# Hyperbolic attention: the asymptotic distance taken in two halves of 512 columns, each releasing its own bank of the norm sums

## The chip, the cores and the metric

The kernel is one program on one core of a Trainium2 chip. It runs a whole small hybrid network (two kinds of mixture layers, four attention variants, residual sums and layer norms) in one launch. The metric is the time of one execution in device microseconds (us), the median of several runs. The engines are named as the profile names them: PE (TensorE), DVE (VectorE), ACT (ScalarE), POOL (GpSimd) and SP (SyncE).

## The reference, cut to what matters

The network works on x of 8 x 512 x 128. Eight layers follow each other, and each adds its result to x after a layer norm. The change touches only the fifth, the hyperbolic attention with 16 heads of 8 channels and a causal mask:

```
qn = jnp.sum(q * q, axis=-1)
kn = jnp.sum(k * k, axis=-1)
qk = jnp.einsum('bhnd,bhmd->bhnm', q, k)
diff_sq = jnp.maximum(qn[..., :, None] - 2.0 * qk + kn[..., None, :], 0.0)
ed = jnp.sqrt(diff_sq + EPS)
ns = qn[..., :, None] + kn[..., None, :]
...
dist_asymp = 0.693 + jnp.log(ed + EPS) + c * ns * 0.25
dist_standard = ed * jnp.sqrt(1.0 + c * ns)
dist = jnp.where(ed < 0.1, dist_taylor, jnp.where(ed > 2.0, dist_asymp, dist_standard))
scores = -beta * dist
...
attn = jax.nn.softmax(scores, axis=-1)
return jnp.einsum('bhnm,bhmd->bhnd', attn, v)
```

For every pair of a query and a key there are two numbers made by matmuls, the squared distance and the sum of the two norms ns. From them come an asymptotic distance (for pairs over 2 apart) and a standard one, of which one is picked.

## The kernel before

The layers run one after the other, each in a block of its own that all engines enter and leave together. The hyperbolic layer is `hyperbolic_fast`. It cuts all pairs of a query and a key (the causal half, packed) into 144 units of 128 x 1024 values; 18 units make a batch entry, 4.5 units a group of four heads. A unit t passes through five engines' queues in this way (t is the loop variable of each engine's program, and each engine executes its queue strictly in the order in which it is written):

- PE `score(t)` (L1605) writes the squared distances of unit t into one of two double banks, `e_ps`. PE `add_norms(t)` (L1620) writes the norm sums into `n_ps`. There is only one `n_ps`, of two banks of 512 columns. A unit fills the first bank from its first piece list (`pieces(t)`, half 0) and the second from half 1: 4 matmuls into each (16 in every ninth bank). So `add_norms(t)` must wait until unit t-1's sums have been read by both their readers, ACT (`log_u_done`) and DVE (`asym_done`).
- ACT takes four passes per unit over 1024 columns: L1750 the log of the squared distance (`log_e2`), L1756 the log of 1 + c ns (`log_u`), which reads `n_ps` and so waits for `add_norms(t)`, L1760 an exp for unit t-1, L1764 the exp of the score for unit t-2.
- POOL adds the two logs in place (L1810, "the sum"), which gives the standard distance's log.
- DVE, in each turn t of its loop: `mark_near(t + 1)` (L1870) reads `e_ps` and marks the near pairs; L1896 computes the asymptotic distance of unit t from `n_ps` and `log_e2` into `dist`; L1901 `copy_predicated` overwrites the near pairs of unit t-1 in `dist` by the standard distance, from two tiles in SBUF.
- Between units lie jobs for later heads and batch entries. In a group job (`("group", b, g)`, 32 in all) PE projects queries and keys into an `e_ps` bank, ACT copies them (L1733), and DVE splits them into halves of 512 columns (L1859 and L1863), ahead of `mark_near`. Where a unit has a job, PE runs `add_norms(t)` ahead of `score(t + 1)`; otherwise behind it. POOL prepares the next entry's norms in small steps after the sums of most units (L1786 to L1797).

A turn's L1896 is what frees `n_ps` last, since it follows L1756 of the same unit in time.

Of the kernel before, what the change touches and what calls it, by code (L numbers as in the profile page):

```python
# [7 lines left out]
ALU = mybir.AluOpType  # L8
# [7 lines left out]
B, T, C = 8, 512, 128  # L16
# [1391 lines left out]
def hyperbolic_fast(nc, X, XT, K, W, saved, flag):  # L1408

    with ExitStack() as ctx:  # L1410
# [7 lines left out]
        DIST, SUMS = 8, 3  # L1418
# [9 lines left out]
        half_curve, falloff, inverse, cap, caps = (s.sb(n, [P, 1]) for n in ("half_curve", "falloff", "inverse", "cap", "caps"))  # L1428
# [6 lines left out]
        log_e2 = s.sb("log_e2", [P, 2, 2 * T])  # L1435
        near = s.sb("near", [P, 3, 2 * T], BF16)
        log_u = s.sb("log_u", [P, SUMS, 2 * T])
        dist = s.sb("dist", [P, DIST, 2 * T])
# [5 lines left out]
        e_ps, n_ps = s.ps("e_ps", [P, 2, 2 * T]), s.ps("n_ps", [P, 2 * T])  # L1444
# [111 lines left out]
        def _(pe):  # L1556
# [40 lines left out]
            def keys_of(tile, h, kind, k, x):  # L1597
                if kind == "own":
                    return tile[:, (h + x) // 2, k, x % 2 * P:(x % 2 + 1) * P]
                return tile[:, h // 2 + x, k, HALF:HALF + P]  # L1600

            def queries(kind, k):
                return slice(k * P + HALF, T) if kind == "own" else slice(k * P, k * P + HALF)
# [16 lines left out]
            def add_norms(t):  # L1620
                if t >= 1:
                    pe.wait_ge(log_u_done, t)
                    pe.wait_ge(asym_done, t)
                for G, kind, k, x, cols in pieces(t):
                    b, g = divmod(G, GROUPS)
                    nc.tensor.matmul(n_ps[:, cols], keys_of(nk, g * PER, kind, k, x), nq_plain[:, b % 2, queries(kind, k)], start=True, stop=False)  # L1626
                    hidden = n_ps[:, cols.start:cols.start + HALF]
                    if kind == "own":
                        ins = nc.tensor.matmul(hidden, (far_turned, far)[x % 2][:], ident[:, HALF:P], start=False, stop=True)
                    else:  # L1630
                        ins = nc.tensor.matmul(hidden, far_pair[:], ident[:, 0:HALF], start=False, stop=True)  # L1631
                ins.then_inc(summed_n, 1)
# [69 lines left out]
        def _(act):  # L1702
# [40 lines left out]
            for t in range(END):  # L1743
                if t < UNITS:
                    n = slots["unit", t]
                    act.wait_ge(near_marked, t + 1)
                    if t >= 2:
                        act.wait_ge(sum_done, t - 1)
                        act.wait_ge(asym_done, t - 1)
                    nc.scalar.activation(log_e2[:, t % 2], e_ps[:, n % 2], ACT.Ln, scale=float(np.exp(LN4)), bias=log_bias).then_inc(log_e2_done, 1)  # L1750
                    for key in after.get(t, ()):
                        job(key)
                    act.wait_ge(summed_n, t + 1)
                    if t >= SUMS:
                        act.wait_ge(picked, t - SUMS + 1)
                    nc.scalar.activation(log_u[:, t % SUMS], n_ps[:], ACT.Ln, scale=params[:, 0:1], bias=one).then_inc(log_u_done, 1)  # L1756
                if 1 <= t <= UNITS:
                    act.wait_ge(sum_done, t)
                    a = log_u[:, (t - 1) % SUMS]
                    nc.scalar.activation(a, a, ACT.Exp, scale=0.5, bias=near_bias).then_inc(near_done, 1)  # L1760
                if 2 <= t <= UNITS + 1:
                    act.wait_ge(picked, t - 1)
                    a = dist[:, (t - 2) % DIST]
                    nc.scalar.activation(a, a, ACT.Exp, scale=falloff[:], bias=lift).then_inc(weighed, 1)  # L1764
                G = group_done(t, 3)
                if G is not None:
                    act.wait_ge(whole, G + 1)
                    if G >= 1:
                        act.wait_ge(spread_done, G)
                    nc.scalar.activation(o_sb[:], o_ps[:], ACT.Copy).then_inc(o_copied, 1)  # L1770
                b = batch_done(t, 6)
                if b is not None:
                    act.wait_ge(turned, b + 1)
                    nc.scalar.activation(OT[:], m_ps[:], ACT.Copy).then_inc(out_copied, 1)
# [45 lines left out]
        def _(dve):  # L1820
# [66 lines left out]
            for t in range(END):  # L1887
# [4 lines left out]
                if t < UNITS:  # L1892
                    dve.wait_ge(log_u_done, t + 1)
                    if t >= DIST:
                        dve.wait_ge(whole, groups_of(t - DIST)[-1] + 1)
                    nc.vector.scalar_tensor_tensor(dist[:, t % DIST], n_ps[:], half_curve[:], log_e2[:, t % 2], ALU.mult, ALU.add).then_inc(asym_done, 1)  # L1896
                if 1 <= t <= UNITS:
                    dve.wait_ge(near_done, t)
                    dve.wait_ge(asym_done, t)
                    dve.wait_ge(near_marked, t)  # L1900
                    nc.vector.copy_predicated(dist[:, (t - 1) % DIST], near[:, (t - 1) % 3].bitcast(mybir.dt.uint16), log_u[:, (t - 1) % SUMS]).then_inc(picked, 1)  # L1901
                if t % BU == 4 and t // BU + 1 < B:
# [1004 lines left out]
```

## Time and profile before

| | us |
|---|---|
| median of 3 runs (2813.23 to 2817.96) | 2817.41 |
| the profiled execution | 2819.17 |
| its span in the trace | 2817.3 |
| hyperbolic layer, first to last unit, from the trace | 1322 to 2027 |

The span is the stretch from the first to the last recorded instruction. What the trace tells has to be read against the profiled execution's own time, which lies 1.8 us above the median. In the trace's rows, a line of the view over time gives the start in us, the duration in us, the engine, the line of the kernel and the operation; a bracket at its end gives the idle time of the engine ahead of it and what ended that. Durations of neighbours on DVE and ACT overlap by some 0.1 us, so that the cost of one in a full queue is the distance of two starts.

### The profile page before, as it was taken

How to read it: one execution, taken by the hardware profiler on the slowest of the kernel's cores; microseconds unless marked ns; L12 is line 12 of the kernel's file. 1: busy time of each engine (PE TensorE's matmuls, PEld its weight loads, DVE VectorE, ACT ScalarE, POOL GpSimd, SP SyncE). 2: the span in 40 equal slices, each digit the busy share in tenths (PEclk: the TensorE clock that was granted, in tenths of full speed). 3: DMA queues.
4: the chain of work that ended last, by engine and by line, in shares of the span. 5: the costliest groups of instructions: out<-in, count | busy, mean ns of one | idle time of the engine just before them, and what ended most of it. 6: DMA issues, size and time to landing. Idle time of an engine off the chain costs nothing. (4 is left out here: it accounts for less than half of the span.)

```text
span 2817.3 us, 49416 instructions
## 1 busy us (share of the span) xinstructions
PE 1998.0 (71%) x17459; PEld 1377.0 (49%) x17459; DVE 1739.9 (62%) x3421; ACT 1382.9 (49%) x2125; POOL 776.0 (28%) x505
## 2 busy tenths in 40 slices
PE   1677659936756559955677676776665888988968
PEld 1344449934633349942344444444343455555545
DVE  3666533353196533346999999999845666666643
ACT  2111225422112315426999999999823344444441
POOL 1000055320000047142876787667401000000000
PEclk7878779966887559977989999988787899999989
DMA  6000023210030014221000000000000000000001
GB/s 204 1 0 0 0 65 103 76 39 29 0 105 16 0 38 116 63 66 42 12 8 9 8 9 8 8 8 9 1 10 7 10 8 9 10 9 9 10 9 30
DMA packets 112507, 82.11 MB, mean 29 GB/s; under 512 B 46233, under 2 KB 102434, under 8 KB 111906
## 3 DMA queue, kind: packets, MB, share of 16 engines
q1 hardware_dynamic: 104098, 62.48, 8.0%
q0 software_dynamic: 8192, 16.79, 2.0%
q8 instruction: 130, 2.13, 0.3%
q14 instruction: 87, 0.71, 0.1%
HBM read 46.06 MB, written 29.29 MB: 27 GB/s over the span
## 5 line engine op out<-in xcount | busy, mean ns | idle before, releaser
L1810 POOL TENSOR_TENSOR hyp_log_u<-hyp_log_u,hyp_log_e 128x1024 f32<-128x1024 f32 x144 | 340.6, 2365 | 217.4 <-ACT hyp_log_u L1756 214.2
L514 POOL DMA_INDIRECT sent<-all_xn,moe_place x128 | 125.4, 980 | 769.6 <-DVE moe_place L677 731.2
L2741 DVE TENSOR_REDUCE dot_least<-dot_q_ps 128x1 f32<-128x128 f32 (+3 forms) x512 | 242.9, 488 | 150.0 <-PE dot_q_ps L2556 143.9
L624 ACT ACTIVATE moe_h<-moe_h_ps,all_b 128x128 f32<-128x128 f32 x680 | 193.8, 368 | 211.6 <-PE moe_h_ps L568 211.6
L1901 DVE COPY_PREDICATED hyp_dist<-hyp_near,hyp_log_u 128x1024 f32<-128x1024 uint16 x144 | 267.9, 1860 | 0.0
L2692 ACT ACTIVATE dot_weights<-dot_k_ps 128x1024 f32<-128x1024 f32 x160 | 163.8, 1023 | 124.6 <-PE dot_k_ps L2586 121.9
L1626 PE MATMUL hyp_n_ps<-hyp_nq_plain,hyp_nk 128*128 128x64 bf16 (+3 forms) x768 | 115.1, 259 | 128.3 <-DVE hyp_dist L1896 128.3
L1616 PE MATMUL hyp_e_ps<-hyp_nq_marked,hyp_nk 128*128 128x64 bf16 (+3 forms) x768 | 155.6, 265 | 70.8 <-ACT hyp_log_e L1750 26.2
L1870 DVE TENSOR_SCALAR_CACHE_REDUCE hyp_near<-hyp_e_ps 128x1024 bf16<-128x1024 f32 x144 | 175.9, 1222 | 29.1 <-PE hyp_e_ps L1617 19.9
L568 PE MATMUL moe_h_ps<-moe_xt,moe_up_weights 128*128 128x128 f32 x1360 | 185.2, 281 | 7.2 <-DVE moe_xt L703 6.6
L1896 DVE SCALAR_TENSOR_TENSOR hyp_dist<-hyp_n_ps,hyp_half_curve,hyp_log_e 128x1024 f32<-128x1024 f32 x144 | 184.3, 1280 | 1.6 <-ACT hyp_log_u L1756 1.5
L1756 ACT ACTIVATE hyp_log_u<-hyp_n_ps,hyp_numbers,hyp_params 128x1024 f32<-128x1024 f32 x144 | 174.3, 1210 | 19.9 <-PE hyp_n_ps L1631 13.3
L578 PE MATMUL moe_y_ps<-all_W,moe_h 128*128 x1360 | 181.2, 276 | 1.1 <-ACT moe_h L624 1.0
L1764 ACT ACTIVATE hyp_dist<-hyp_dist,hyp_numbers,hyp_falloff 128x1024 f32<-128x1024 f32 x144 | 179.0, 1243 | 0.1
L521 POOL DMA_INDIRECT moe_back<-returned,moe_place x128 | 122.8, 959 | 192.3 <-DMA returned<-moe_ys 154.5
L568 PEld LDWEIGHTS moe_h_ps<-moe_xt,moe_up_weights 128*128 128x128 f32 x1360 | 170.4, 197 | 9.1 <-DVE moe_xt L703 8.1
L1750 ACT ACTIVATE hyp_log_e<-hyp_e_ps,hyp_numbers 128x1024 f32<-128x1024 f32 x144 | 160.6, 1115 | 15.2 <-DVE hyp_near L1870 15.2
L578 PEld LDWEIGHTS moe_y_ps<-all_W,moe_h 128*128 128x128 f32 x1360 | 166.7, 193 | 1.8 <-issue 1.8
L1760 ACT ACTIVATE hyp_log_u<-hyp_log_u,hyp_numbers 128x1024 f32<-128x1024 f32 x144 | 166.0, 1153 | 0.3 <-POOL hyp_log_u L1810 0.3
L1626 PEld LDWEIGHTS hyp_n_ps<-hyp_nq_plain,hyp_nk 128*128 128x128 bf16 x768 | 66.5, 102 | 198.9 <-issue 184.1
L196 PE MATMUL ln_turned_ps<-all_const,ln_xn 128*128 128x128 f32 x192 | 43.4, 375 | 167.6 <-DVE ln_xn L184 163.7
L2584 PE MATMUL dot_k_ps<-dot_shift,dot_pick 128*128 128x512 bf16 (+3 forms) x512 | 154.5, 302 | 0.8 <-ACT dot_shift L2682 0.8
(469 smaller groups left out, 4843.5 us busy)
## 6 DMA issues: line engine op xcount, KB each, us to landing
moe_xs<-sent SPq DMA_DIRECT2D x38, 256.0 KB, 3.1
returned<-moe_ys SPq DMA_DIRECT2D x38, 256.0 KB, 2.5
nys_edge_cols<-in_L_attn_b_adj_cols SPq DMA_DIRECT2D x16, 512.0 KB, 3.7
dot_ks<-dot_kraw SPq DMA_DIRECT2D x128, 32.0 KB, 1.9
sent<-in_x SPq DMA_DIRECT2D x4, 736.0 KB
sent<-in_x SPq DMA_DIRECT2D x2, 1248.0 KB
all_W<-in_L_ffn_W SPq DMA_DIRECT2D x1, 2048.0 KB
sent<-all_xn,moe_place POOLq DMA_INDIRECT x128, 2.2
```

What stands on the lines that cost most here:

```text
L568: ins = nc.tensor.matmul(h_ps[:, n % 2, j, :], up_weights[:, n % 3, j * P:(j + 1) * P], xt[:, q % 2, k, :], start=True, stop=True)
L578: ins = nc.tensor.matmul(y_ps[:, order["quad", q] % 2, k, :], h[:, n % 3, j, :], W["W2"][:].rearrange("p e j c -> p (e j c)")[:, bass.ds(( ...
L624: ins = nc.scalar.activation(h[:, n % 3, j, :], h_ps[:, n % 2, j, :], ACT.Relu, bias=W["b1"][:, bass.ds(e * HC + j, 1)])
L1626: nc.tensor.matmul(n_ps[:, cols], keys_of(nk, g * PER, kind, k, x), nq_plain[:, b % 2, queries(kind, k)], start=True, stop=False)
L1756: nc.scalar.activation(log_u[:, t % SUMS], n_ps[:], ACT.Ln, scale=params[:, 0:1], bias=one).then_inc(log_u_done, 1)
L1760: nc.scalar.activation(a, a, ACT.Exp, scale=0.5, bias=near_bias).then_inc(near_done, 1)
L1764: nc.scalar.activation(a, a, ACT.Exp, scale=falloff[:], bias=lift).then_inc(weighed, 1)
L1810: nc.gpsimd.tensor_tensor(a, a, log_e2[:, t % 2], ALU.add).then_inc(sum_done, 1)
L1870: nc.vector.tensor_scalar(near[:, t % 3], e_ps[:, n % 2], 0.0, None, ALU.min, ALU.min, accum_out=least[:, t:t + 1]).then_inc(near_marked, 1)
L1896: nc.vector.scalar_tensor_tensor(dist[:, t % DIST], n_ps[:], half_curve[:], log_e2[:, t % 2], ALU.mult, ALU.add).then_inc(asym_done, 1)
L1901: nc.vector.copy_predicated(dist[:, (t - 1) % DIST], near[:, (t - 1) % 3].bitcast(mybir.dt.uint16), log_u[:, (t - 1) % SUMS]).then_inc(pic ...
L2741: nc.vector.tensor_reduce(least[:, G % 2, i, j:j + 1], o[:, 0:(i + 1) * P], AX.X, ALU.max, negate=True).then_inc(max_done, 1)
```

## The change

L1896, one DVE instruction over 1024 columns, becomes two over 512, each of which counts `asym_done` up. All waits on `asym_done` are rescaled. In `add_norms(t)`, the matmuls into the first bank of `n_ps` wait for the first half alone (2t - 1), and the first matmul into the second bank waits for the second half (2t). No matmul, no activation and no DMA is added, removed or moved.

```
             def add_norms(t):
                 if t >= 1:
                     pe.wait_ge(log_u_done, t)
-                    pe.wait_ge(asym_done, t)
+                    pe.wait_ge(asym_done, 2 * t - 1)
+                later = False
                 for G, kind, k, x, cols in pieces(t):
                     b, g = divmod(G, GROUPS)
+                    if t >= 1 and cols.start >= T and not later:
+                        later = True
+                        pe.wait_ge(asym_done, 2 * t)
                     nc.tensor.matmul(n_ps[:, cols], keys_of(nk, g * PER, kind, k, x), nq_plain[:, b % 2, queries(kind, k)], start=True, stop=False)
...
-                        act.wait_ge(asym_done, t - 1)
+                        act.wait_ge(asym_done, 2 * (t - 1))
...
-                    nc.vector.scalar_tensor_tensor(dist[:, t % DIST], n_ps[:], half_curve[:], log_e2[:, t % 2], ALU.mult, ALU.add).then_inc(asym_done, 1)
+                    for half in (slice(0, T), slice(T, 2 * T)):
+                        nc.vector.scalar_tensor_tensor(dist[:, t % DIST, half], n_ps[:, half], half_curve[:], log_e2[:, t % 2, half], ALU.mult, ALU.add).then_inc(asym_done, 1)
                 if 1 <= t <= UNITS:
                     dve.wait_ge(near_done, t)
-                    dve.wait_ge(asym_done, t)
+                    dve.wait_ge(asym_done, 2 * t)
```

DVE's queue in a unit with a group job, before (unit 85; each row is a line of the kernel, the operation, the tile written, the tiles read and the shape):

```order
L1859 SCALAR_TENSOR_TENSOR hyp_qs<-hyp_high,all_const,hyp_e_ps 128x512
L1863 SCALAR_TENSOR_TENSOR hyp_kraw<-hyp_high,all_const,hyp_e_ps 128x512
L1870 TENSOR_SCALAR hyp_near,hyp_least<-hyp_e_ps 128x1024
L1896 SCALAR_TENSOR_TENSOR hyp_dist<-hyp_n_ps,hyp_half_curve,hyp_log_e 128x1024
L1901 COPY_PREDICATED hyp_dist<-hyp_near,hyp_log_u 128x1024
```

The same place of the changed kernel, whose lines stand some lines lower in the file:

```order
L1863 SCALAR_TENSOR_TENSOR hyp_qs<-hyp_high,all_const,hyp_e_ps 128x512
L1867 SCALAR_TENSOR_TENSOR hyp_kraw<-hyp_high,all_const,hyp_e_ps 128x512
L1874 TENSOR_SCALAR hyp_near,hyp_least<-hyp_e_ps 128x1024
L1901 SCALAR_TENSOR_TENSOR hyp_dist<-hyp_n_ps,hyp_half_curve,hyp_log_e 128x512 x2
L1906 COPY_PREDICATED hyp_dist<-hyp_near,hyp_log_u 128x1024
```

The one instruction has become two of half the width, and all else keeps its place in the queue.

PE's queue at the norm sums of one unit, before. The semaphores are shown by the name of their first owner in the program: `ln2_copied1` is `asym_done` here, and `ln2_turned0` is `log_u_done`.

```order
L1626 MATMUL hyp_n_ps<-hyp_nq_plain,hyp_nk 128x448 [waits ln2_copied1,ln2_turned0]
L1629 MATMUL hyp_n_ps<-hyp_ident,hyp_far 128x64
L1626 MATMUL hyp_n_ps<-hyp_nq_plain,hyp_nk 128x64
L1631 MATMUL hyp_n_ps<-hyp_ident,hyp_far_pair 128x64
L1626 MATMUL hyp_n_ps<-hyp_nq_plain,hyp_nk 128x448
L1629 MATMUL hyp_n_ps<-hyp_ident,hyp_far_turned 128x64
L1626 MATMUL hyp_n_ps<-hyp_nq_plain,hyp_nk 128x64
L1631 MATMUL hyp_n_ps<-hyp_ident,hyp_far_pair 128x64
```

The same in the changed kernel:

```order
L1630 MATMUL hyp_n_ps<-hyp_nq_plain,hyp_nk 128x448 [waits ln2_copied1,ln2_turned0]
L1633 MATMUL hyp_n_ps<-hyp_ident,hyp_far 128x64
L1630 MATMUL hyp_n_ps<-hyp_nq_plain,hyp_nk 128x64
L1635 MATMUL hyp_n_ps<-hyp_ident,hyp_far_pair 128x64
L1630 MATMUL hyp_n_ps<-hyp_nq_plain,hyp_nk 128x448 [waits ln2_copied1]
L1633 MATMUL hyp_n_ps<-hyp_ident,hyp_far_turned 128x64
L1630 MATMUL hyp_n_ps<-hyp_nq_plain,hyp_nk 128x64
L1635 MATMUL hyp_n_ps<-hyp_ident,hyp_far_pair 128x64
```

The matmuls are the same in the same order; the fifth, the first one into the second bank, has a wait of its own.

## Rows read from the trace of the kernel before

**Rows 1.** Stretch; length; busy us of PE, PEld, DVE, ACT, POOL; clock; DMA.

```profile
1322.00:2027.00 705.00, 495.91 (x5589) 294.37 (x5592) 662.38 (x765) 683.75 (x689) 502.72 (x235) 0.91 0.05 8
```

**Rows 2.** Groups of instructions, that stretch: xcount | busy us, mean ns | idle before.

```profile
L1896 DVE SCALAR_TENSOR_TENSOR hyp_dist<-hyp_n_ps,hyp_half_curve,hyp_log_e 128x1024 f32<-128x1024 f32 x144 | 184.3, 1280 | 1.6 <-ACT hyp_log_u L1756 1.5
```

**Rows 3.** Waits, same stretch: who waited for whom, us in total, times, longest.

```profile
PE hyp_n_ps L1626 <- DVE hyp_dist L1896: 128.3, 118, 2.6
...
ACT hyp_log_u L1756 <- PE hyp_n_ps L1631: 13.3, 21, 0.9
...
ACT hyp_log_u L1756 <- PE hyp_n_ps L1629: 5.6, 11, 1.0
```

**Rows 4.** Over time: units 85 and 86, group job to ACT's late start.

```profile
1741.68 0.75 DVE L1859 SCALAR_TENSOR_TENSOR hyp_qs<-hyp_high,all_const,hyp_e_ps 128x512 f16<-128x512 f16 x1 [0.51 <-ACT hyp_high L1733]
...
1743.00 1.22 DVE L1870 TENSOR_SCALAR_CACHE_REDUCE hyp_near<-hyp_e_ps 128x1024 bf16<-128x1024 f32 x1
...
1744.14 1.28 DVE L1896 SCALAR_TENSOR_TENSOR hyp_dist<-hyp_n_ps,hyp_half_curve,hyp_log_e 128x1024 f32<-128x1024 f32 x1
...
1745.57 0.35 PE L1626 MATMUL hyp_n_ps<-hyp_nq_plain,hyp_nk 128*128 128x448 bf16 x1 [1.38 <-DVE hyp_dist L1896]
...
1745.84 0.35 PE L1626 MATMUL hyp_n_ps<-hyp_nq_plain,hyp_nk 128*128 128x448 bf16 x1
...
1746.32 1.20 ACT L1756 ACTIVATE hyp_log_u<-hyp_n_ps,hyp_numbers,hyp_params 128x1024 f32<-128x1024 f32 x1 [0.42 <-PE hyp_n_ps L1631]
```

**Rows 5.** Over time: unit 99, the norm sums and ACT's late start.

```profile
1811.39 0.53 PE L1626 MATMUL hyp_n_ps<-hyp_nq_plain,hyp_nk 128*128 128x448 bf16 x1 [1.38 <-DVE hyp_dist L1896]
...
1811.89 0.56 PE L1626 MATMUL hyp_n_ps<-hyp_nq_plain,hyp_nk 128*128 128x448 bf16 x1
...
1812.65 1.20 ACT L1756 ACTIVATE hyp_log_u<-hyp_n_ps,hyp_numbers,hyp_params 128x1024 f32<-128x1024 f32 x1 [0.93 <-PE hyp_n_ps L1631]
```

**Rows 6.** Stretches of the matmuls of rows 4 and 5, columns as in rows 1.

```profile
1745.60:1746.20 0.60, 0.60 (x9) 0.41 (x10) 0.60 (x1) 0.31 (x1) 0.60 (x1) 1.00 0.32 55
1811.40:1812.40 1.00, 1.00 (x8) 0.56 (x9) 1.00 (x1) 0.33 (x1) 0.27 (x1) 0.50 0.04 4
```

**Rows 7.** Over time: units 77 and 78, PE's scores up to the norm sums.

```profile
1705.08 1.28 DVE L1896 SCALAR_TENSOR_TENSOR hyp_dist<-hyp_n_ps,hyp_half_curve,hyp_log_e 128x1024 f32<-128x1024 f32 x1
...
1706.53 0.37 PE L1617 MATMUL hyp_e_ps<-hyp_qs,hyp_ks 128*128 128x192 f16 x1
...
1706.69 0.58 PE L1626 MATMUL hyp_n_ps<-hyp_nq_plain,hyp_nk 128*128 128x448 bf16 x1
```

**Rows 8.** Over time: ACT in unit 83.

```profile
1730.44 1.10 ACT L1750 ACTIVATE hyp_log_e<-hyp_e_ps,hyp_numbers 128x1024 f32<-128x1024 f32 x1
1731.61 1.20 ACT L1756 ACTIVATE hyp_log_u<-hyp_n_ps,hyp_numbers,hyp_params 128x1024 f32<-128x1024 f32 x1
```

**Rows 9.** Over time: POOL's sums and DVE's copies in units 74 and 75.

```profile
1687.62 2.36 POOL L1810 TENSOR_TENSOR hyp_log_u<-hyp_log_u,hyp_log_e 128x1024 f32<-128x1024 f32 x1 [1.90 <-ACT hyp_log_u L1756]
...
1689.42 1.72 DVE L1901 COPY_PREDICATED hyp_dist<-hyp_near,hyp_log_u 128x1024 f32<-128x1024 uint16 x1
...
1693.52 2.37 POOL L1810 TENSOR_TENSOR hyp_log_u<-hyp_log_u,hyp_log_e 128x1024 f32<-128x1024 f32 x1 [3.54 <-ACT hyp_log_u L1756]
...
1694.71 2.34 DVE L1901 COPY_PREDICATED hyp_dist<-hyp_near,hyp_log_u 128x1024 f32<-128x1024 uint16 x1
```

**Rows 10.** Over time: sum, copy and POOL's next step, units 85 and 98.

```profile
1743.16 2.36 POOL L1810 TENSOR_TENSOR hyp_log_u<-hyp_log_u,hyp_log_e 128x1024 f32<-128x1024 f32 x1
...
1745.34 1.35 DVE L1901 COPY_PREDICATED hyp_dist<-hyp_near,hyp_log_u 128x1024 f32<-128x1024 uint16 x1
1745.48 1.73 POOL L1788 TENSOR_SCALAR hyp_norm_high<-hyp_norms,all_const 128x512 bf16<-128x512 f32 x1
...
1810.98 0.69 POOL L1788 TENSOR_SCALAR hyp_norm_high<-hyp_norms,all_const 128x512 bf16<-128x512 f32 x1
...
1811.16 1.66 DVE L1901 COPY_PREDICATED hyp_dist<-hyp_near,hyp_log_u 128x1024 f32<-128x1024 uint16 x1
```

## The prediction

> **What bounds the kernel now.** I read the table of stretches first, cut to the time in which the 144 units run. ACT is busy for 683.75 of 705 us there, DVE for 662.38, PE for 495.91 [rows 1]. So ACT sets this layer's pace, DVE is close behind, and what ACT idles is what a better order could win. The layers run one after the other, so a microsecond saved here is one saved at the end.
>
> Next the view of waits, to see what ACT idles for. The reader should look at L1756, the pass that reads the norm sums: it waited for PE's last norm sum 21 + 11 = 32 times, for 13.3 + 5.6 = 18.9 us [rows 3], nearly all of ACT's idle time. PE in turn waited for L1896 before 118 of the 143 norm sums that have a predecessor, for 128.3 us [rows 3]. The circle is thus L1896, norm sums, L1756, and the change cuts into it.
>
> Then the view over time, to see what a stall is made of. In unit 85 a group job lets ACT finish its copy, DVE starts behind it after 0.51 us of idling, takes two halves (1741.68 to 1743.00), the marking, and only then L1896 at 1744.14. It ends at 1745.42, PE begins the norm sums 0.15 us later, and ACT, idle for 0.42 us, starts at 1746.32 [rows 4]. I went through all 32 stalls in this way. They are of three kinds:
> - 15 like unit 86, the matmuls at the clock's upper level (2.4 GHz; granted 1.00): from the first matmul into bank one to the first into bank two 0.27 us [rows 4, 6].
> - 11 like unit 99, with the clock at 1.2 GHz (granted 0.50) for some or all of the matmuls: the same distance is 0.50 us, the wait 0.93 us [rows 5, 6]; in two of those counted below only about 0.40.
> - 6 like unit 78: L1896 ends at 1706.36, but PE is still at the scores when that release arrives, and starts the norm sums at 1706.69 with no gap [rows 7]. Here PE is late.
>
> Beside these, 15 starts of L1756 come less than 0.25 us late, too little for the view to call it a wait. In unit 83, the log pass starts at 1730.44 and L1756 1.17 us after it [rows 8], where 1.00 us is usual.
>
> **The change, part by part.** *DVE's price.* No row shows L1896 at half width. The nearest are L1859 and L1863, the same operation over 512 columns out of PSUM: two of them take 1743.00 - 1741.68 = 1.32 us from start to start [rows 4], while the whole L1896 takes 1745.34 - 1744.14 = 1.20 us [rows 4, 10]. So a split costs 0.12 us, and the 144 of [rows 2] 17.3 us of DVE time. From below, a split costs 0 (1.20 us of columns in any cut). From above, it costs 0.30: two recorded durations of L1863's width, 0.75 each [rows 4], end to end. I take 0.12, as the operation and the width are the same.
>
> The Trainium skill's page "VectorE: DVE Perf Modes", in its section on the TRN2 errata, gives VectorE out of PSUM a fixed cost of 120 cycles per instruction beside its columns, 125 ns at 0.96 GHz; by it, an estimate, the splits would add 18 us to DVE. The rows' 0.12 agrees.
>
> *What hides it.* Next in DVE's queue is the copy L1901, and its end is not set by its start. In unit 74 the copy starts at 1689.42 and ends at 1691.14; in unit 75 it starts 0.6 us earlier relative to POOL's sum, yet ends at the same place: 1.16 us after the sum's end in both (1687.62 + 2.36 = 1689.98; 1693.52 + 2.37 = 1695.89) [rows 9]. A copy that comes while POOL's sum runs waits for it. Of 142 copies 114 end 1.15 to 1.27 us after the sum, and 20 more come while POOL's next step has begun and wait for that. For these 134 a start 0.12 us later is a shorter wait. The other 8, in units where POOL has nothing to do, end 0.12 us later; what follows them are units whose L1756 has 0.3 us or more to spare. If the cover were gone, all 17.3 us would count (below).
>
> The Trainium skill's page "SBUF — State Buffer", section "Who interferes with whom", says that a VectorE instruction with two inputs in SBUF and a GpSimd instruction that reads SBUF share a port, and that the later one is fully blocked. By that rule the copy loses just its overlap, and the trace agrees.
>
> *PE's gain.* The first bank is released halfway, so its matmuls are done before the second half ends, if PE is free: the 1.38 us for which PE waited in [rows 4, 5] leave room for it. What remains behind the second half is one bank's matmuls. ACT's start then moves earlier by the first bank's matmuls less the split's price: 0.27 - 0.12 = 0.15 us at the upper clock, 0.50 - 0.12 = 0.38 at the lower, 0.28 where it changed between. The extra wait on PE stands ahead of the second bank's matmuls alone; behind it queue the scores of unit t + 1 (in units with a job), which start just as much earlier. ACT's own waits are only renumbered: nothing.
>
> *The sum.* Where L1896 starts is fixed in these stalls by ACT's copy of the group job or by POOL's sum, so the gain of a stall is kept, except where a second stall follows in the next unit and takes its start from further back.
> - Upper clock: 4 of the 15 stand ahead of a stall in which PE is late, and 2 share theirs with the next unit's stall. 9 x 0.15 = 1.35 us.
> - Lower clock: 1 of the 11 is followed by a PE-late stall. 8 x 0.38 + 2 x 0.28 = 3.6 us.
> - PE late: 6 x 0.
> - Short ones: 12 of the 15 have a whole gain to take, 12 x 0.15 = 1.8 us.
>
> Together 6.75 us. The profiled execution would go from 2819.17 (span 2817.3, and 1.9 us around it) to 2812.4; it was 1.8 us slower than the median, so against the median I forecast 2817.41 - 6.75 = 2810.7 us.
>
> **The rivals.**
>
> *A. The gain is given back at the second group job of a batch entry: no change.* In unit 85, as in the six others of its kind, the copy comes at 1745.34, 0.18 us before the sum ends at 1745.52, and POOL's next step, ready at 1745.48, waits behind it and takes 1.73 us. In unit 98 the step was there first, took its own 0.69 us, and the copy at 1811.16 waited for it: it ended 1.84 us behind that step's start instead of 1.21 [rows 10]. With the split, the copy in unit 85 comes 0.06 us before the sum's end. For my forecast: it is still first. Against: it is close, and a price above 0.18 turns it. Then these 7 copies end some 0.6 us later, and in 5 of them L1756 two units on has too little room, so 5 x 0.5 = 2.5 us, with the gain of that stall. That leaves 3 to 4 us of gain, 2814.
>
> *B. DVE becomes the bound: slower.* If the copies did not take up the delay, 17.3 us more on an engine with 705 - 662 = 43 us of idling, most of it in places where it waits for ACT's group copies, would go into the circle: 17.3 - 6.75 = 10.5 us, 2828. It decides from the point where a copy's end follows its start, which 8 of 142 do. The Trainium skill's page "VectorE: DVE Perf Modes", with the fixed cost of its errata section, speaks for this rival.
>
> *C. More than I count.* If halves cost nothing, each stall gains all of the first bank's matmuls: 9 x 0.27 + 8 x 0.50 + 2 x 0.40 + 12 x 0.17 = 9.3 us; and if the 11 stalls that I gave nothing (6 PE-late, 5 ahead of such) gained 0.3 us each, 12.6 us: 2804.8.
>
> *D. The clock's level shifts.* Stalls of one pattern cost 0.42 us at the upper level and 0.93 at the lower [rows 4, 5]. Matmuls in two bursts may fall under another level: ten stalls changing level are worth 5 us either way, 2806 or 2816.
>
> **How the numbers follow.** The forecast (a gain of 5 to 9 us) gets 0.48, A 0.25, B 0.08, C 0.06, D 0.13 in equal parts up and down. The time is the forecast's, 2810.7; its own range is 2808 to 2813. For 8 in 10 the range goes from C's 2804.5 to 2820: the upper price of 0.30 leaves 8 x 0.20 + 2 x 0.10 = 1.8 us of gain and makes A sure, 2.5 us, so 2818, and the runs before spread by 1 to 4 us. About 0.2%, 5.6 us, is what a measurement of this kernel can tell from no change, and the forecast lies just past it. Faster by more: 0.38 of the forecast's 0.48, C, and half of D: 0.50. Within: the rest of the forecast, A and the half of D that takes the gain away, less 0.04 of A for a price at its upper end: 0.38. Slower by more: B and that 0.04: 0.12.
>
> **What would show it.** Right: the two halves start 0.66 us apart and cost 0.12 us more than the whole; ACT's waits in L1756 fall from 18.9 us to about 13; the copies still end 1.16 us behind the sums; PE's wait for L1896 turns into two, with the first bank's matmuls done when the second comes; in the units of unit 85's kind the copy still goes ahead of POOL's step. Wrong: halves 0.75 us apart; copies there of 1.9 us or more; DVE without idling ahead of the group jobs; or fewer stalls gone than counted, with PE late in more of them than 6.

## The result

The changed kernel takes 2813.45 us (median of 12 runs, 2809.03 to 2817.84), the kernel before 2820.03 us in 12 runs beside it (2813.23 to 2833.86). The ratio is 0.9966, with a 95% interval from 0.9953 to 0.9979: 6 to 13 us faster. The forecast was 2810.7 us and a gain of 6.75. The medians lie 6.6 us apart; the time is 2.75 us above the forecast because the kernel before, too, is now 2.6 us above the median that the forecast started from. In the two traces the span falls from 2817.3 to 2809.9 us, by 7.4; of that, 6.9 us lie between the first and the last start of the pass over the norm sums (703.90 us before, 697.04 after). The experiments are compared by this distance, "the stage", beside their ratios. Every trace is of one execution, and executions of one kernel differ: those of the changed kernel spread over 9 us, with mean granted clocks of 0.858 to 0.869. A count of places at one clock level is thus that execution's.

First the table of stretches for the changed kernel, over the part that answers to [rows 1] (the same columns):

```profile
1321.50:2019.60 698.10, 499.78 (x5589) 292.82 (x5592) 653.58 (x909) 682.91 (x689) 501.48 (x235) 0.94 0.05 9
```

ACT is as busy as before and idles less. DVE has 144 more instructions and yet 9 us less busy time, and the granted clock has risen from 0.91 to 0.94. Where DVE's time went, the groups of the page show, for the copy and the halves:

```profile
L1906 DVE COPY_PREDICATED hyp_dist<-hyp_near,hyp_log_u 128x1024 f32<-128x1024 uint16 x144 | 241.2, 1675 | 0.0
...
L1901 DVE SCALAR_TENSOR_TENSOR hyp_dist<-hyp_n_ps,hyp_half_curve,hyp_log_e 128x512 f32<-128x512 f32 x288 | 202.4, 744 | 1.4 <-ACT hyp_log_u L1760 1.2
```

The distance costs 202.4 us instead of the 184.3 of [rows 2]. The copies absorb it: they took 267.9 us before, 241.2 now, and of 142 still 113 end 1.14 to 1.28 us behind POOL's sum (114 before).

The view of waits, for the lines that answer to [rows 3] (engine, tile and line waiting, who is waited for, us in total, times, longest), from the layer's first unit on:

```profile
PE hyp_n_ps L1630 <- DVE hyp_dist L1901: 86.4, 95, 2.3
...
PEld hyp_n_ps L1630 <- DVE hyp_dist L1901: 27.1, 98, 0.3
...
ACT hyp_v L1719 <- PE hyp_e_ps L1584: 6.9, 7, 1.2
...
ACT hyp_log_u L1760 <- PE hyp_n_ps L1635: 5.0, 21, 0.5
...
ACT hyp_log_u L1760 <- PE hyp_n_ps L1633: 3.3, 8, 1.2
```

ACT waits 8.3 us for norm sums, 18.9 before. PE's one wait has become two: the weight load ahead of bank two waits 98 times, 0.28 us each. And a row has grown that the prediction does not speak of: L1719, ACT's copy of the values, waits 6.9 us for PE. Before, that row stood at

```profile
ACT hyp_v L1715 <- PE hyp_e_ps L1584: 2.2, 2, 1.2
```

The view over time for unit 86, answering to [rows 4]:

```profile
1737.94 1.41 DVE L1901 SCALAR_TENSOR_TENSOR hyp_dist<-hyp_n_ps,hyp_half_curve,hyp_log_e 128x512 f32<-128x512 f32 x2
...
1738.84 0.35 PE L1630 MATMUL hyp_n_ps<-hyp_nq_plain,hyp_nk 128*128 128x448 bf16 x1 [0.85 <-DVE hyp_dist L1901]
...
1739.26 1.32 DVE L1906 COPY_PREDICATED hyp_dist<-hyp_near,hyp_log_u 128x1024 f32<-128x1024 uint16 x1
1739.37 1.73 POOL L1792 TENSOR_SCALAR hyp_norm_high<-hyp_norms,all_const 128x512 bf16<-128x512 f32 x1
1739.40 0.10 PEld L1630 LDWEIGHTS hyp_n_ps<-hyp_nq_plain,hyp_nk 128*128 128x128 bf16 x1 [0.25 <-DVE hyp_dist L1901]
1739.41 0.36 PE L1630 MATMUL hyp_n_ps<-hyp_nq_plain,hyp_nk 128*128 128x448 bf16 x1
...
1739.89 1.20 ACT L1760 ACTIVATE hyp_log_u<-hyp_n_ps,hyp_numbers,hyp_params 128x1024 f32<-128x1024 f32 x1 [0.18 <-PE hyp_n_ps L1635]
```

The two halves take 1739.26 - 1737.94 = 1.32 us from start to start, as forecast. Bank one's matmuls begin at 1738.84 and are done when the second half ends at 1739.35. PE begins bank two 0.06 us later, where it took 0.15 us before, so that ACT waits 0.18 us instead of 0.42. The copy goes ahead of POOL's step by 0.11 us.

The stalls whose matmuls ran at 1.2 GHz before gained most: the 11 waited for 0.29 to 0.93 us; 9 of them now wait 0.19 us, with matmuls at 2.4 GHz, or not at all. Two stalls went the other way: in units 5 and 113 the level fell, and they wait 0.45 us (0.41 before). Unit 99, of [rows 5], is one of the two that stayed:

```profile
1805.45 0.53 PE L1630 MATMUL hyp_n_ps<-hyp_nq_plain,hyp_nk 128*128 128x448 bf16 x1 [0.17 <-DVE hyp_dist L1901]
...
1806.77 1.21 ACT L1760 ACTIVATE hyp_log_u<-hyp_n_ps,hyp_numbers,hyp_params 128x1024 f32<-128x1024 f32 x1 [0.45 <-PE hyp_n_ps L1635]
```

The loss lies at the starts of batch entries. At unit 18, the last norm step of POOL, the scores that wait for it, the values' matmuls and ACT's copy, after:

```profile
1397.87 2.20 POOL L1801 TENSOR_TENSOR hyp_nq_plain<-hyp_norm_rest,hyp_norm_mid 128x512 bf16<-128x512 f32 x1
...
1400.28 0.35 PE L1616 MATMUL hyp_e_ps<-hyp_nq_marked,hyp_nk 128*128 128x448 bf16 x1 [1.96 <-issue]
...
1401.31 2.06 PE L1580 MATMUL hyp_e_ps<-hyp_Wv,all_XT 128*128 128x128 f32 x8
...
1403.30 1.61 PE L1584 MATMUL hyp_e_ps<-hyp_Wv,all_XT 128*64 128x128 f32 x16
...
1404.96 0.42 ACT L1719 ACTIVATE hyp_v<-hyp_e_ps 128x256 f32<-128x256 f32 x1 [1.04 <-PE hyp_e_ps L1584]
```

and before:

```profile
1402.41 0.35 PE L1616 MATMUL hyp_e_ps<-hyp_nq_marked,hyp_nk 128*128 128x448 bf16 x1 [1.72 <-issue]
...
1403.47 1.16 PE L1580 MATMUL hyp_e_ps<-hyp_Wv,all_XT 128*128 128x128 f32 x8
...
1404.55 1.09 PE L1584 MATMUL hyp_e_ps<-hyp_Wv,all_XT 128*64 128x128 f32 x16
...
1406.10 0.44 ACT L1715 ACTIVATE hyp_v<-hyp_e_ps 128x256 f32<-128x256 f32 x1
```

The same 24 matmuls take 3.6 us instead of 2.17. The table of stretches gives their granted clock, 0.57 after and 1.00 before:

```profile
1401.31:1404.90 3.59, 3.59 (x28) 3.19 (x27) 3.36 (x5) 2.61 (x3) 1.86 (x1) 0.57 0.14 23
```

```profile
1403.47:1405.60 2.13, 2.13 (x24) 1.81 (x24) 2.12 (x3) 2.13 (x3) 2.06 (x1) 1.00 0.05 8
```

PE is done with its norm sums earlier now, but its next work, the entry's first scores, still waits for POOL's step: it idles 1.96 us instead of 1.72, and soon after works at the lower level (the first score still took 0.35 us here, as before). Five of the seven entries newly pay some 1.2 us each for it; one (unit 54) paid already before, one (unit 126) does not pay.

Unit by unit, from start to start of the pass over the norm sums, the stage changed by (us): the 15 stalls at 2.4 GHz -3.0, the 11 at 1.2 GHz -6.7, the 6 where PE is late -1.0, the 15 short ones -2.2, the 7 entry starts +6.0, all others +0.1: together -6.9.

### The profile page after: what moved, and what is told of

The parts are those of the page before. It is cut to its first block and busy times, and to the rows that moved or that the text cites. A ratio compares the mean times of both kernels' runs of the same rounds, so it can differ in the third digit from the quotient of the medians.

```text
span 2809.9 us, 49560 instructions
## 1 busy us (share of the span) xinstructions
PE 2002.5 (71%) x17459; PEld 1374.9 (49%) x17459; DVE 1731.3 (62%) x3565; ACT 1382.1 (49%) x2125; POOL 774.6 (28%) x505
## 5 line engine op out<-in xcount | busy, mean ns | idle before, releaser
L1906 DVE COPY_PREDICATED hyp_dist<-hyp_near,hyp_log_u 128x1024 f32<-128x1024 uint16 x144 | 241.2, 1675 | 0.0
L1616 PE MATMUL hyp_e_ps<-hyp_nq_marked,hyp_nk 128*128 128x64 bf16 (+3 forms) x768 | 148.9, 258 | 85.0 <-ACT hyp_log_e L1754 38.0
L1901 DVE SCALAR_TENSOR_TENSOR hyp_dist<-hyp_n_ps,hyp_half_curve,hyp_log_e 128x512 f32<-128x512 f32 x288 | 202.4, 744 | 1.4 <-ACT hyp_log_u L1760 1.2
L1630 PE MATMUL hyp_n_ps<-hyp_nq_plain,hyp_nk 128*128 128x64 bf16 (+3 forms) x768 | 127.9, 256 | 100.4 <-DVE hyp_dist L1901 86.4
L1874 DVE TENSOR_SCALAR_CACHE_REDUCE hyp_near<-hyp_e_ps 128x1024 bf16<-128x1024 f32 x144 | 175.9, 1222 | 32.2 <-PE hyp_e_ps L1617 23.3
```

The lines of the kernel that those rows point to most:

```text
L1874: nc.vector.tensor_scalar(near[:, t % 3], e_ps[:, n % 2], 0.0, None, ALU.min, ALU.min, accum_out=least[:, t:t + 1]).then_inc(near_marked, 1)
L1901: nc.vector.scalar_tensor_tensor(dist[:, t % DIST, half], n_ps[:, half], half_curve[:], log_e2[:, t % 2, half], ALU.mult, ALU.add).then_in ...
```

## The experiments

Two theories. **One, the overlap:** bank one's matmuls run beside the second half. **Two, the clock:** the change alters how long PE idles ahead of its bursts, so that the level at the stalls rises and falls at the entries' starts. The ratios below are to the kernel before.

### wait_both: the halves without the overlap

```
-                    pe.wait_ge(asym_done, 2 * t - 1)
+                    pe.wait_ge(asym_done, 2 * t)
...
-                    if t >= 1 and cols.start >= T and not later:
-                        later = True
-                        pe.wait_ge(asym_done, 2 * t)
```

> The changed kernel with the two halves on DVE, but the norm sums of both banks wait for the second half, as before the change. Theory one (the early release of bank one is the whole of the gain, and the copies hide the split's 0.12 us): each of some 32 stalls grows by 0.12 us against the kernel before, so 3 to 4 us slower than before, a ratio of about 1.001. Rival (DVE pays for the split, the copies hide nothing): 17 us slower, 1.006. If the halves themselves brought the gain, by whatever they move on DVE: as the changed kernel, 0.997.

Measured: 2826.1 us, ratio 1.0012 [0.9992, 1.0032], not to be told from the kernel before; the stage is 709.4 us, 5.5 over before. Unit 86:

```profile
1745.55 1.40 DVE L1897 SCALAR_TENSOR_TENSOR hyp_dist<-hyp_n_ps,hyp_half_curve,hyp_log_e 128x512 f32<-128x512 f32 x2
...
1747.10 0.35 PE L1626 MATMUL hyp_n_ps<-hyp_nq_plain,hyp_nk 128*128 128x448 bf16 x1 [1.50 <-DVE hyp_dist L1897]
...
1747.85 1.20 ACT L1756 ACTIVATE hyp_log_u<-hyp_n_ps,hyp_numbers,hyp_params 128x1024 f32<-128x1024 f32 x1 [0.54 <-PE hyp_n_ps L1631]
```

The stall is 0.42 + 0.12; at the lower level it is 1.05 us instead of 0.93. Of the 5.5 us, 4.4 are longer waits for norm sums (23.3 us in all, 18.9 before). The split costs 0.12 us at a stall and not 17.3 us in all, which the interval excludes (up to 1.0032, some 9 us): the copies hide the rest. And without the early release nothing is gained.

### before_fill: the clock alone, without the split

The kernel before, with five matmuls whose results are overwritten, ahead of the scores where PE idles before a late norm sum:

```
                 o = slot(("unit", t))
+                if any(j[0] == "group" for j in after.get(t - 2, ())) and not after.get(t - 1):
+                    for _ in range(5):
+                        nc.tensor.matmul(o[:, 0:T], ident[:], nq_plain[:, t // BU % 2], start=True, stop=True)
```

> The kernel before, with five matmuls of 512 bf16 columns more on PE ahead of the scores that follow a group job by two units, so that PE idles some 0.3 us instead of 1.38 ahead of the norm sums on which ACT waits. Nothing is released earlier. Theory two (a good part of the change's gain is the clock: shorter idling of PE ahead of the norm sums keeps its upper level): the 11 stalls at the lower level shrink from 0.93 to about 0.41 us and those with PE late too, 4 to 7 us faster than before, ratio 0.9975 to 0.9985. Theory one alone (only the earlier release counts): no change, 1.000, or slower if the matmuls come in the way of the scores.

Measured: 2814.13 us, ratio 0.9979 [0.9967, 0.9992]. All 11 stalls at 1.2 GHz now wait 0.41 us or less (-5.2 us together), and those at 2.4 GHz throughout keep their 0.41 to 0.42, but for units 7 and 60. The stalls in which PE is late, which I had expected to shrink too, still wait 0.62 to 0.72 us in five of six. Units 7, 18 and 25 got worse by 0.75, 1.15 and 1.3 us. So a part of what the split gave can be had from the clock alone.

### fill_values: the loss at the entries' starts

The changed kernel, with such matmuls ahead of an entry's first score:

```
                 o = slot(("unit", t))
+                if t and t % BU == 0:
+                    for _ in range(6):
+                        nc.tensor.matmul(o[:, 0:T], ident[:], nq_plain[:, (t // BU + 1) % 2], start=True, stop=True)
```

> The changed kernel, with six matmuls of 512 bf16 columns more on PE at the start of batch entries 1 to 7, into the bank that the next scores overwrite, while PE waits there for POOL's last norm step. In the changed kernel PE is idle for 1.96 us at that place, then the matmuls of the values job run at the lower clock level and ACT waits some 1.05 us for them in five units where it did not before. Theory two (the longer idling lets the clock fall, and that costs these waits): with PE busy, the level stays up, the values job takes 2.2 us instead of 3.7, ACT's waits there vanish, 5 to 7 us less than the changed kernel, ratio to the kernel before 0.994 to 0.995. Rival (the values job comes late for another reason, POOL's norm step or the bank's release): as the changed kernel, 0.9966, or slower by the matmuls added.

Measured: 2809.34 us, ratio 0.9954 [0.9939, 0.9970]. Unit 18, the added matmuls (one of the six has no record), the values' and ACT's copy, which no longer waits:

```profile
1397.01 1.24 PE L1609 MATMUL hyp_e_ps<-hyp_nq_plain,hyp_ident 128*128 128x512 bf16 x5 [0.68 <-ACT hyp_log_e L1757]
...
1399.13 1.16 PE L1580 MATMUL hyp_e_ps<-hyp_Wv,all_XT 128*128 128x128 f32 x8
...
1400.22 1.09 PE L1584 MATMUL hyp_e_ps<-hyp_Wv,all_XT 128*64 128x128 f32 x16
...
1401.77 0.44 ACT L1722 ACTIVATE hyp_v<-hyp_e_ps 128x256 f32<-128x256 f32 x1
```

Six entries gain, 7.1 us together, unit 54's old loss among them. But the stage is only 2.5 us shorter than the changed kernel's: in the seventh unit of an entry, where PE idles 2.14 us ahead of the output's transposes, the transposes now run at the lower level, and ACT waited 1.17 us in each of six entries. In the changed kernel such waits stood in two (0.91 and 1.17 us), though in five entries PE had idled the same 2.14 to 2.15. Unit 60 here:

```profile
1607.93 1.11 PE L1695 MATMUL hyp_m_ps<-all_const,hyp_O 128*128 128x128 f32 x4 [2.14 <-DVE hyp_O L1921]
...
1611.86 1.20 ACT L1763 ACTIVATE hyp_log_u<-hyp_n_ps,hyp_numbers,hyp_params 128x1024 f32<-128x1024 f32 x1 [1.17 <-PE hyp_n_ps L1636]
```

The granted clock over the stage is 0.90, lower than the changed kernel's 0.94, though the stage is shorter: it matters at which places the level is low, not how much of the time.

### steps_early: the entry's wait taken away at its cause

The changed kernel with POOL's norm steps one unit earlier in an entry:

```
-    6: step_of[3:4], 7: step_of[4:5], 8: step_of[5:7], 9: step_of[7:8], ... 16: step_of[14:15]}
+    6: step_of[3:4], 7: step_of[4:7], 8: step_of[7:8], 9: step_of[8:9], ... 15: step_of[14:15]}
```

> The changed kernel, with POOL's norm steps of the second and third kind one unit earlier, so that the last one is done at unit 15 of an entry rather than 16. PE then need not wait for it ahead of the first scores of the next entry. Theory two: the idling of 1.96 us there becomes shorter, the clock stays up, ACT's waits of 1.05 us at the values job vanish: 5 to 7 us less than the changed kernel, ratio to before 0.994 to 0.995. Rival: POOL's steps, packed closer, keep the port from the copies at other units and the stalls come back there: 0.997 or above.

Measured: 2821.36 us, ratio 0.9991 [0.9972, 1.0010]. PE idles some 0.85 us ahead of an entry's scores and 1.3 us ahead of the values, and the wait of the values is gone, but the copies now meet POOL's steps in other units: 60 of 142 end over 1.5 us behind the sum, 29 in the changed kernel. ACT's waits for norm sums are

```profile
ACT hyp_log_u L1760 <- PE hyp_n_ps L1633: 13.2, 20, 1.2
...
ACT hyp_log_u L1760 <- PE hyp_n_ps L1635: 8.6, 25, 1.0
```

21.8 us instead of 8.3, in an execution of 2828.28 us, 7 above the median. The gain is eaten, as the expectation's rival had it.

### fill_two, fill_all and before_all: the clock's level held

fill_two is fill_values with six more such matmuls ahead of the transposes; fill_all has those of before_fill too (save one unit per entry); before_all is the kernel before with all three.

```
                 if b is not None:
+                    if t + 2 < UNITS:
+                        o = slot(("unit", t + 2))
+                        for _ in range(6):
+                            nc.tensor.matmul(o[:, 0:T], ident[:], nq_plain[:, t // BU % 2], start=True, stop=True)
                     pe.wait_ge(normed, (b + 1) * GROUPS)
```

> The changed kernel with TensorE kept at work in two of its idle places: six 512-column matmuls whose results are overwritten ahead of the first score of an entry (as in fill_values), and six more ahead of the output transposes five units into an entry (2.14 us of idling there). No work is left out. Theory two (the clock's level follows how long TensorE idled just before): the values matmuls stay at 2.2 us and the seven waits of 1.0 to 1.2 us behind them stay away, and the seventh unit of each entry, which waited 1.17 us at 1.2 GHz in fill_values, waits about 0.2 us: first to last pass over the norm sums 697 - 7.1 - 1.5 = 688.5 us, ratio to the kernel before 0.993 to 0.9945. Rival (the level depends on something else, and falls at another place as it did in fill_values): waits of about 1 us turn up in a third group of units, 692 us or more, ratio 0.9955 or above.

> fill_two with five more such matmuls ahead of the score two units behind a group job, where TensorE idles before the late norm sums. No work is left out. Theory two: every stall lies at 2.4 GHz, so those still at 0.45 us (units 99 and 117 of the changed kernel, and 63 and 81 in fill_values) go to 0.19; little more than fill_two, 687 to 689 us, ratio 0.993 to 0.9945. Rival: the fillers delay scores and the level falls elsewhere; ratio 0.9955 or above.

> The kernel before (asymptotic distance whole) with the same three groups of filler matmuls as fill_all. No work is left out. This holds the clock's level alike in both, so that fill_all against this run is the split's own worth. Theory one (the overlap of bank one's matmuls with the second half has a worth of its own): stalls at 0.41 to 0.42 us here against 0.19 in fill_all, 26 to 32 of them at about 0.22 less what a neighbour shares, and 2.2 us from the short ones: 7 to 8.5 us between the two; this run at 696 to 697 us, ratio 0.997 to 0.998. Rival (the split works by the clock alone): the two are within 2 us of each other.

| | us, median | ratio, interval | stage, us | mean clock of the stage |
|---|---|---|---|---|
| fill_two | 2806.42 | 0.9944 [0.9926, 0.9962] | 688.97 | 0.94 |
| fill_all | 2806.71 | 0.9947 [0.9928, 0.9965] | 687.96 | 0.96 |
| before_all | 2815.06 | 0.9976 [0.9957, 0.9995] | 698.42 | 0.96 |

Unit 60 in fill_two: the filler, the transposes and ACT's wait.

```profile
1608.49 1.47 PE L1696 MATMUL hyp_e_ps<-hyp_nq_plain,hyp_ident 128*128 128x512 bf16 x6
...
1610.74 0.66 PE L1699 MATMUL hyp_m_ps<-all_const,hyp_O 128*128 128x128 f32 x4 [0.78 <-DVE hyp_O L1925]
...
1613.69 1.21 ACT L1767 ACTIVATE hyp_log_u<-hyp_n_ps,hyp_numbers,hyp_params 128x1024 f32<-128x1024 f32 x1 [0.21 <-PE hyp_n_ps L1636]
```

The 1.17 us are 0.20 to 0.22 in all six entries, and no waits of that size turn up elsewhere, though four stalls of fill_two fell to the lower level and went from 0.19 to 0.45 us: fill_two and fill_all have the lowest times of this study, medians of 7 us under the changed kernel's, though the intervals of the ratios still overlap a little (0.9953 to 0.9962 for fill_two).

fill_all against before_all, at one and the same mean clock, is the split's own worth: 698.42 - 687.96 = 10.5 us of the stage, 8.4 us between the medians. It is more than I expected (7 to 8.5); 1.4 us come from a single stall in unit 9 of before_all, which waits 1.62 us there and 0.93 without fillers, and 2.1 us from five units (the 16th of an entry) whose waits of 0.30 to 0.33 us neither fill_all nor the kernel before has. ACT's waits for norm sums, fill_all first, then before_all:

```profile
ACT hyp_log_u L1770 <- PE hyp_n_ps L1641: 4.1, 21, 0.4
...
ACT hyp_log_u L1770 <- PE hyp_n_ps L1639: 1.9, 9, 0.3
```

```profile
ACT hyp_log_u L1766 <- PE hyp_n_ps L1637: 9.9, 21, 1.6
...
ACT hyp_log_u L1766 <- PE hyp_n_ps L1635: 4.1, 14, 0.5
```

So the split has a worth of its own, theory one: some 7 us with the level held high at the stalls of the kernel before (10.5 less the 1.4 of unit 9 and the 2.1 of those five). Of theory two it is shown that the level at single places adds some and takes some without fillers; that the length of PE's idling is what sets it is not (two_waits, below).

### quarters: twice the cuts

```
-                    for half in (slice(0, T), slice(T, 2 * T)):
-                        nc.vector.scalar_tensor_tensor(dist[:, t % DIST, half], n_ps[:, half], half_curve[:], log_e2[:, t % 2, half], ALU.mult, ALU.add).then_inc(asym_done, 1)
+                    for n in range(4):
+                        part = slice(n * T // 2, (n + 1) * T // 2)
+                        ins = nc.vector.scalar_tensor_tensor(dist[:, t % DIST, part], n_ps[:, part], half_curve[:], log_e2[:, t % 2, part], ALU.mult, ALU.add)
+                        if n % 2:
+                            ins.then_inc(asym_done, 1)
```

> The changed kernel with the asymptotic distance in four instructions of 256 columns; the second releases bank one and the fourth bank two. No work is left out. Price by the prediction's step: 3 x 0.12 = 0.36 us per unit instead of 0.12, so bank two comes 0.24 us later, a stall at 2.4 GHz is 0.43 us instead of 0.19, and the copies, still pinned to GpSimd's sums, hide the rest, except in the units of unit 85's kind, where the copy now comes about 0.18 us behind the sum's end, GpSimd's next step goes first and the copy ends some 0.6 us later (the prediction's rival A, whose threshold is passed here). Theory: the split's gain is gone, 0.24 x about 38 stalls = 9 us and 2.5 us of rival A, ratio 1.000 to 1.002; the seven copies end 1.7 us or more behind the sums. Rival (the price isn't hidden): 144 x 0.24 = 34.6 us more than the changed kernel, ratio about 1.009. Rival (fixed cost overlaps and quarters cost no more than halves): 0.9966 as before.

Measured: 2828.66 us, ratio 1.0024 [1.0006, 1.0041]. Unit 85 and the stall behind it:

```profile
1744.87 2.36 POOL L1814 TENSOR_TENSOR hyp_log_u<-hyp_log_u,hyp_log_e 128x1024 f32<-128x1024 f32 x1
1745.85 1.66 DVE L1902 SCALAR_TENSOR_TENSOR hyp_dist<-hyp_n_ps,hyp_half_curve,hyp_log_e 128x256 f32<-128x256 f32 x4
...
1747.20 0.69 POOL L1792 TENSOR_SCALAR hyp_norm_high<-hyp_norms,all_const 128x512 bf16<-128x512 f32 x1
1747.42 1.66 DVE L1909 COPY_PREDICATED hyp_dist<-hyp_near,hyp_log_u 128x1024 f32<-128x1024 uint16 x1
...
1748.05 1.21 ACT L1760 ACTIVATE hyp_log_u<-hyp_n_ps,hyp_numbers,hyp_params 128x1024 f32<-128x1024 f32 x1 [0.43 <-PE hyp_n_ps L1635]
```

Four quarters take 1747.42 - 1745.85 = 1.57 us, 0.37 over the whole of [rows 4, 10]: 0.12 for each cut. The Trainium skill's page "VectorE: DVE Perf Modes", section on the TRN2 errata, gives 120 cycles, 125 ns at 0.96 GHz, for each further instruction out of PSUM; both cuts agree. The copy now comes 0.19 us behind the sum's end, POOL's step is ahead of it, and the copy ends 1.85 us behind the sum (1749.08 against 1747.23). In the seven units of unit 85's kind it is 1.82 to 1.85, where the changed kernel has 1.17 to 1.20. This is the prediction's rival A, from its own threshold on. The loss against the changed kernel is 10.6 us of the stage although the entry starts became 7.2 us faster together (PE, later with its norm sums, idles less there). That is more than I had expected: 10 stalls behind group jobs wait 0.7 us, at the lower level, and about as many next units, which had not waited, wait 0.17 to 0.85 us behind the late copies.

### two_waits and one_wait: what a wait itself costs

In the changed kernel PE begins bank two 0.06 us behind its release, but bank one 0.14 to 0.15. Bank one waits for two semaphores, bank two for one. two_waits gives the changed kernel's bank two a second wait, for a release that has already come; one_wait leaves the norm sums of the kernel before only one in units without a job, by moving the other ahead of the scores.

```
                         later = True
+                        pe.wait_ge(log_u_done, t)
                         pe.wait_ge(asym_done, 2 * t)
```

```
                 if t >= 1:
-                    pe.wait_ge(log_u_done, t)
+                    if after.get(t):
+                        pe.wait_ge(log_u_done, t)
                     pe.wait_ge(asym_done, t)
...
+                    if t >= 1 and not jobs:
+                        pe.wait_ge(log_u_done, t)
                     if t + 1 < UNITS:
                         score(t + 1)
```

> The changed kernel with ACT's release (already given by then) waited for a second time ahead of the first matmul into bank two, so that this matmul waits for two semaphores as the first one into bank one does. No work is left out. Theory (a matmul behind two waits starts about 0.15 us after the release, behind one 0.06): bank two starts 0.14 to 0.15 us behind the second half's end, and the typical stall at 2.4 GHz is 0.28 us instead of 0.19. Rival (TensorE starts sooner because it idled only 0.25 us): 0.06 and 0.19 us as in the changed kernel.

> The kernel before (distance whole), with the wait for ACT's release moved ahead of the scores in units without a job, so that the norm sums there wait for the distance alone. No work is left out. Theory as in two_waits: the norm sums start 0.06 instead of 0.14 to 0.15 us behind the distance's end although TensorE idled 1.4 us, the typical stall at 2.4 GHz is 0.33 us instead of 0.42; about 38 stalls and short waits x 0.09 = 3 us, less shared ones; ratio 0.998 to 1.000. Rival (the length of the idling sets it): 0.15 and 0.42 us as before, ratio 1.000; a loss (above 1.001) if the scores are held back by the moved wait.

two_waits (one run, 2811.88 us), unit 86, and one_wait, unit 122:

```profile
1739.06 1.40 DVE L1902 SCALAR_TENSOR_TENSOR hyp_dist<-hyp_n_ps,hyp_half_curve,hyp_log_e 128x512 f32<-128x512 f32 x2
...
1740.61 0.35 PE L1631 MATMUL hyp_n_ps<-hyp_nq_plain,hyp_nk 128*128 128x448 bf16 x1 [0.22 <-DVE hyp_dist L1902]
...
1741.08 1.21 ACT L1761 ACTIVATE hyp_log_u<-hyp_n_ps,hyp_numbers,hyp_params 128x1024 f32<-128x1024 f32 x1 [0.26 <-PE hyp_n_ps L1636]
```

```profile
1926.20 1.28 DVE L1899 SCALAR_TENSOR_TENSOR hyp_dist<-hyp_n_ps,hyp_half_curve,hyp_log_e 128x1024 f32<-128x1024 f32 x1
...
1927.54 0.36 PE L1627 MATMUL hyp_n_ps<-hyp_nq_plain,hyp_nk 128*128 128x448 bf16 x1 [1.22 <-DVE hyp_dist L1899]
...
1928.30 1.21 ACT L1759 ACTIVATE hyp_log_u<-hyp_n_ps,hyp_numbers,hyp_params 128x1024 f32<-128x1024 f32 x1 [0.33 <-PE hyp_n_ps L1632]
```

With two waits PE starts 0.15 us behind the second half's end (1740.46) though it idled only 0.22; with one it starts 0.06 behind the distance's end (1927.48) though it idled 1.22. The number of semaphores decides, not the idling: bank two starts 0.06 us behind its release in 95 units of the changed kernel and 0.15 in 96 of two_waits, and one_wait has both, 0.06 in 66 units, and 0.15 in 45 that keep both waits side by side (44 with a job, and the last one, which has no scores between them). In time one_wait is 2821.63 us, ratio 0.9985 [0.9967, 1.0003]: no proven gain; in its trace the level fell at other stalls.

The trace of two_waits tells something of the entries' starts, too. PE idles 1.87 to 1.91 us there, little less than in the changed kernel, yet the values come at the upper level in five entries of seven. Unit 36, the first scores and the values' first matmuls:

```profile
1490.82 0.35 PE L1616 MATMUL hyp_e_ps<-hyp_nq_marked,hyp_nk 128*128 128x448 bf16 x1 [1.87 <-issue]
...
1491.97 1.16 PE L1580 MATMUL hyp_e_ps<-hyp_Wv,all_XT 128*128 128x128 f32 x8
```

Against the changed kernel's trace the entries' starts are 4.9 us faster and the stalls some 5 us slower, and the stage is the same (697.18 us). What the split loses at the entries can thus come and go; whether it does so by these 0.05 to 0.09 us or from one execution to the next, two traces don't tell.

## Why the prediction came out as it did

The gain was forecast within 0.2 us and the time within 3, but that the number came so near is luck: two misses of about 6 us each cancelled, more gained at the stalls than counted and 6.0 us lost at a place that the sum leaves out. ACT's waits for norm sums fell to 8.3 us, further than the 13 that I had named as a sign. By steps:

- **DVE's price and its cover: right.** 1.32 against 1.20 us, hidden by the copies, which end where they did. wait_both shows it alone: the price appears at the stalls, not 144 times. Rival B (2828 us) did not come.
- **"9 x 0.15 = 1.35 us" at the upper clock: too small.** A stall there gained 0.23 us: the matmuls of bank one less the split's price, 0.15, as worked out, and 0.09 more since bank two's first matmul waits for one semaphore instead of two (two_waits, one_wait). I had held PE's start behind a release constant. All 15 together gained 3.0 us. Nine gained 0.21 to 0.23, the four ahead of a late PE or of another stall included. Three (units 77, 81 and 128) gained 0.26 to 0.42: I had counted them to the upper level by the first bank's matmuls, but the second bank's ran in part at 1.2 GHz. Unit 60, and units 5 and 113, where the level fell, gained nothing.
- **"8 x 0.38 + 2 x 0.28 = 3.6 us" at the lower clock: too small.** The step took the level for given. It rose in 8 of the 11 stalls, and the class gained 6.7 us. before_fill shows that the level alone is worth 5.2 us there.
- **"PE late: 6 x 0": nearly.** -1.0 us, from three gains of 0.4 to 0.6 us and a loss of 0.45 in unit 96. The short ones: 1.8 forecast, 2.2 measured.
- **Missed: the entries' starts, +6.0 us.** The step that failed is "behind it queue the scores of unit t + 1", as far as it names a gain alone. I followed what stands behind the norm sums in PE's queue only as a gain ("start just as much earlier"). At an entry's start the scores wait for POOL, not for the norm sums, so being done earlier meant idling longer, and the values came at 1.2 GHz. fill_values shows that the idle place is where it is lost: with PE at work there, all of it comes back. That the 0.2 us more of idling lowered the level is not shown.
- **Rival A** did not come: the copy stayed 0.11 us ahead of POOL's step. quarters shows that it comes where the prediction put its threshold. **Rival D** came, but in both directions at once, a few us up at the stalls and 6 down at the entries, not one or the other. **Rival C**'s gain, up to 12.6 us, is near the 10.5 us between before_all and fill_all, but not for its reason: the halves did cost 0.12 us, and in the six units in which PE had been late the two traces differ by 0.01 us or less.

That work in place of the idling keeps the level up at that place is shown by the fillers. What sets it where PE idles stays open: the length of one idling alone does not.

## What to carry to other kernels

Here, an early release of half a buffer was worth the consumer's work on that half, less the split's price; look for the price's cover in the next instruction of the splitting engine, and know from which point the cover fails. When a change makes TensorE ready earlier, follow it to its next wait: if that one stands still, TensorE only idles longer and may go on at half its clock. Before a split is judged, fill such gaps with matmuls whose results are overwritten; here the ratio went from 0.9966 to 0.9944, with intervals that overlap a little. Filling one gap alone moved part of the loss to the next.

## What the runs showed of the hardware that was not expected

A matmul behind two semaphores began 0.14 to 0.15 us after the later one, behind one 0.06, whatever the idling before it (0.2 to 2.6 us with two, 0.2 to 1.3 with one).

After 1.95 to 1.96 us of idling between bursts the values' matmuls had a mean granted clock of 0.54 to 0.57 in five entries of seven, 0.71 in a sixth and 1.00 in the last; before, after at most 1.79 us, it was 0.59 in one of seven and 1.00 in the others. The length of the idling alone does not decide. In two_waits 1.87 us were followed by 0.71 in one entry and 1.00 in another; in wait_both 1.62 and 1.63 us by 0.68 and 0.69, but 1.65 and 1.76 us by 1.00. Ahead of the transposes 2.14 us gave 0.66 us for four matmuls in four entries of the changed kernel, and 1.11 in the fifth and in fill_values. The Trainium skill's page "TensorE: Matmul & The Clock Gate", section "A second HAM failure mode: psum-queue depth-cycling", describes such swings between the two levels where PE idles briefly between groups of matmuls; the trace agrees, with 0.57 against 1.00 for the same 24 matmuls.
